# Attention scores from fp32 q and k in four 32-row strips

## The chip, the cores and the metric

One Trainium2 chip; the program runs on 1 core. The metric is the time of one execution in device microseconds. The comparison is of two kernels that compute the same.

## The reference

Four layers run one after another over 2 batches of 1024 tokens with 128 features, in fp32: an FFN of small units, attention with rotary position (16 heads of 8), the same FFN again, a mixture of 8 experts, a two-way Mamba2 layer and the experts again, each on a layer-normalised input and added to the residual `x`. What matters here is the attention:

```python
q, k = _rope(q), _rope(k)                      # (b, t, 16 heads, 8)
scores = jnp.einsum('bhqd,bhkd->bhqk', q, k) / math.sqrt(D)
w = jax.nn.softmax(scores, axis=-1)
out = jnp.einsum('bhqk,bhkd->bhqd', w, v)
```

## The kernel before

The program has two stages. The first holds the first FFN of both batches, the attention, the second FFN of batch 0 and the routing of its tokens; the second holds the experts and Mamba. The change lies in the first stage (class `Attention` and `ffn_and_attention`), whose five engines each follow an order written out by hand, with semaphores between them.

**Attention.** The work is 16 blocks (`BLOCKS`, 2 batches x 4 groups of four heads x 2 halves of the queries), each of 16 units (8 key tiles x 2 pairs of heads): 256 units. A unit is two score matmuls into two PSUM banks (`scores`, line 545), one exponential over both banks on ScalarE (`exp`, line 553), and two products with v (`weigh`, line 566), which are four strips of 32 columns over two units. There are three pairs of score banks (`SB`) and four buffers for the exponentials (`PB`). A score matmul waits for the exponential three units before it, an exponential for the product four units before it. At the end of a block VectorE copies the sums out (`finish`, line 583), PE transposes them (`turn`, line 574), and VectorE divides and adds to `x`.

**q and k.** Projections (line 331) are followed by a bias and the rotation on VectorE (`rope`, lines 348 and 354). To get fp32-like scores from bf16 matmuls, q and k are split in three bf16 parts (`leading`, `middle`, `rests`, `last`, lines 380 to 397), stored to DRAM (`store`, lines 404 and 406), and loaded per group of heads as 96 rows that hold all pairs of parts (`load_heads`, lines 519 and 520). Three of the rows hold a shift, zero as a rule (`load_shift`, line 532). Whether a shift is needed at all (the general path, `shift_sync`, `shift_tensor`, `shift_vector`) is read by the engines from a flag that VectorE works out from the greatest q and k of a batch (`peak_of`, `bound_factors`, `bound_flag`).

**Order around it.** PE works through 256 units; at unit w it issues the scores of w and, at even w, the products of w-4 and w-3, so that scores of an odd and the next even unit stand together. Beside them, at fixed units, stands the side work: at unit 5 the transposition of the block before, outputs and projections of the FFNs, transpositions of normalised tiles, q/k/v of batch 1 in blocks 4 and 5, logits and counts of the routing. Side products go through one PSUM bank. VectorE does the side work's share between two `finish`: units of the FFN (`add`), statistics, an inverse root by iteration (`invert`), `normalise`. Before the first score PE does the v products, the transpositions 4 and 5 and the projection of the second FFN. SP issues the setup loads, then the stores and loads of batch 0, and behind the loads of the second head group `setup.clear`: eight DMAs that fill the experts' tables in DRAM with zeros (lines 230 and 231, 9.6 MB). Line 703 clears the shift's rows. POOL has fills and additions, and at the end 16 scatter DMAs of the routing (line 1244).

Of the kernel before, what the change touches and what calls it, by code (L numbers as in the profile page):

```python
# [16 lines left out]
P = 128  # L17
# [11 lines left out]
PARTS = 3  # L29
HG = 4  # L30
HGROUPS = HEADS // HG
QK_ROWS = PARTS * PARTS * HD
QK_PAD = 96
# [13 lines left out]
def host_constants():  # L47
# [8 lines left out]
    c["rope_sin"] = np.tile(np.repeat(sin, 2, axis=0) * sign[:, None], (HEADS, 1))  # L56
    c["head_of_row"] = np.kron(np.eye(HEADS, dtype=np.float32), np.ones((HD, 1), np.float32))
# [138 lines left out]
class Setup:  # L196
# [39 lines left out]
    def vector(self, dve):  # L236
        nc, core = self.core.nc, self.core
        nc.vector.memset(core.eps[:], LN_EPS).then_inc(self.set, 1)
        nc.vector.memset(core.wout[0:M, 1, :], 0.0).then_inc(self.set, 1)
        nc.vector.memset(core.wout[M:P, 0, :], 0.0).then_inc(self.set, 1)  # L240
# [27 lines left out]
class Attention:  # L268
# [3 lines left out]

    def __init__(self, core, name):
        nc = core.nc
        self.core, self.name, self.ctx = core, name, core.early
        dram = lambda n, shape, dt: nc.dram_tensor(f"{name}_{n}", shape, dt).ap()
        self.q_parts = dram("q_parts", (B, HEADS, PARTS, HD, T), BF16)
        self.k_parts = dram("k_parts", (B, HEADS, 2 * PARTS - 1, HD, T), BF16)  # L280
        self.shift = dram("shift", (B, HEADS, PARTS, T), BF16)
# [3 lines left out]
        self.loads = [("w_qkv", self.w[:], d["w_qkv"]), ("b_qk", self.b_qk[:], d["b_qk"]), ("rope_cos", self.cos[:], d["rope_cos"]),  # L285
                      ("rope_sin", self.sin[:], d["rope_sin"]), ("b_v", self.b_v[:], d["b_v"].to_broadcast([P, D])),
                      ("head_of_row", self.head_of_row[:], d["head_of_row"])]
        core.await_together("w_qkv", self.loads[:1])
        core.await_together("attention", self.loads[1:])

    def open(self, ctx):
# [3 lines left out]
        psum = lambda n, shape: ctx.enter_context(nc.psum_tensor(f"{name}_{n}", shape, F32))  # L295
        self.v = sb("v", [P, TILES, HEADS, 32])
        self.q = [sb(f"q{i}", [QK_PAD, HG, T], BF16) for i in range(2)]
        self.k = [sb(f"k{i}", [QK_PAD, HG, T], BF16) for i in range(2)]
# [3 lines left out]
        self.work = sb("work", [P, 8, GT])  # L302
        self.t_cos, self.t_sin, self.rot, self.rest = (self.work[:, 2 * i:2 * i + 2, :] for i in range(4))
        self.parts = sb("parts", [D, 2, PARTS, T], BF16)
        self.zero = sb("zero", [P, 1, T // 4], BF16)
        self.peaks, self.peak, self.bound_rows = sb("peaks", [D, 2, GROUPS]), sb("peak", [D, 2, B]), sb("bound_rows", [D, B])
        self.bound, self.flag = sb("bound", [1, B]), sb("flag", [1, B], I32)
        self.top, self.top_rest = sb("top", [P, HG, TPB]), sb("top_rest", [P, HG, TPB])
        self.top_parts = sb("top_parts", [P, PARTS, HG, TPB], BF16)
        self.ps_s, self.ps_av = psum("ps_s", [P, self.SB, 2, BANK]), psum("ps_av", [P, BANK])  # L310
        self.ps_side = psum("ps_side", [P, 1, BANK])
        self.v_filled, self.zeroed, self.shift_clear, self.padded = (sem(n) for n in ("v_filled", "zeroed", "shift_clear", "padded"))
        self.qk_done, self.v_done, self.v_read, self.qk_read, self.rot_done = (sem(n) for n in ("qk_done", "v_done", "v_read", "qk_read", "rot_done"))
        self.part0, self.rest_done, self.part1, self.part2 = (sem(n) for n in ("part0", "rest_done", "part1", "part2"))
        self.peaked, self.rows_done, self.bound_done, self.flagged, self.scratch = (
            sem(n) for n in ("peaked", "rows_done", "bound_done", "flagged", "scratch"))
        self.landed = [sem(f"heads{i}") for i in range(2)]
# [3 lines left out]
        self.shifting = [{n: sem(f"shift{b}_{n}") for n in ("free", "landed", "scored", "maxed", "own", "split", "stored")} for b in range(B)]  # L321
# [3 lines left out]
    def project(self, pe, side, i):  # L325
# [3 lines left out]
        def qk(s):  # L329
            bank = side.take(pe, ("qk", i, s), self.qk_read, 4 * i + s + 1)  # L330
            nc.tensor.matmul(bank, self.w[:, s, :], xT[:, i * GT:(i + 1) * GT], start=True, stop=True).then_inc(self.qk_done, 1)

        def v():
            bank = side.take(pe, ("v", i), self.v_read, i + 1)
# [6 lines left out]

    def rope(self, dve, side, i):
        nc = self.core.nc
        at = slice((i % 2) * GT, (i % 2) * GT + GT)
# [6 lines left out]
        if i:  # L351
            dve.wait_ge(self.rest_done, 2 * i)
        for k in range(2):
            nc.vector.tensor_tensor(self.rot[:, k, :], self.t_cos[:, k, :], self.t_sin[:, k, :], ALU.add).then_inc(self.rot_done, 1)  # L354
# [10 lines left out]
    def peak_of(self, dve, i):  # L365

        nc = self.core.nc
        dve.wait_ge(self.rot_done, 2 * i + 2)
        nc.vector.tensor_reduce(self.peaks[:, :, i:i + 1], self.rot, AX_X, ALU.max, apply_absolute_value=True).then_inc(self.peaked, 1)

    def columns(self, i):
        return slice((i % 2) * GT, (i % 2) * GT + GT)

    def leading(self, eng, copy, i):

        if i >= 2:
            eng.wait_ge(self.scratch, 16 * (3 * PARTS - 1))
# [9 lines left out]
    def rests(self, dve, i):  # L387
        if i:
            dve.wait_ge(self.part2, 2 * i)
# [1905 lines left out]
```

## Time and profile before

| | us |
|---|---|
| median of 3 runs | 933.51 (931.54 to 933.57) |
| profiled execution | 926.35 |
| its span, first to last instruction | 924.6 |
| PE busy | 798.8 (86%) |
| ScalarE busy | 533.0 (58%) |
| VectorE busy | 517.4 (56%) |
| POOL busy | 331.4 (36%) |
| first and last exponential of the attention | 78.35 and 355.5 |

The stage with the attention is the first 359 us of the span. A share of busy time is a mean over stages; what a change in one stage is worth is read from the waits in that stage. Rows of a timeline say when an instruction (or a run of equal ones) started, how long it took, and in brackets how long the engine was idle before it and what released it. A matmul's end is modelled, so the next one can start before it; starts are better to work with.

### The profile page before, as it was taken

What the parts mean: (1) busy time and instruction counts of PE and PEld (TensorE: products, weight loads), DVE (VectorE), ACT (ScalarE), POOL (GpSimd) and SP (SyncE); (2) the same over time, 40 slices, a digit from 0 to 9 for tenths busy, and PEclk for the clock granted to TensorE, in tenths of its full rate; (3) what the DMA queues carried; (4) which work ended last, traced back from release to release, by engine and by line L of the source; (5) the groups of instructions that cost most, each with busy time, mean ns of one, the idle gap of its engine ahead of it and who ended that gap; (6) DMA issues with size and microseconds to landing.
All of it is one profiled execution on the core that took longest, in us unless ns stands there. A gap on an engine that the chain in (4) does not pass through costs nothing. (4 is left out here: it accounts for less than half of the span.)

```text
span 924.6 us, 14117 instructions
## 1 busy us (share of the span) xinstructions
PE 798.8 (86%) x4712; PEld 456.6 (49%) x4712; DVE 517.4 (56%) x1383; ACT 533.0 (58%) x813; POOL 331.4 (36%) x326
## 2 busy tenths in 40 slices
PE   1446999999999997999988987898998877999992
PEld 0321232322223322676665655676776765777771
DVE  6877241432355413873356568999789955433341
ACT  3426988799898896752255464754746323433330
POOL 8310000110100061237532367567766550474332
PEclk9967999999999998999999999899999997999997
DMA  7539982043022011011310010000000010121212
GB/s 258 156 107 183 215 172 53 1 119 79 3 51 54 1 47 27 21 36 54 108 30 19 16 51 1 1 2 1 1 1 1 20 55 16 38 72 49 77 48 80
DMA packets 63682, 53.74 MB, mean 58 GB/s; under 512 B 10268, under 2 KB 53777, under 8 KB 63352
## 3 DMA queue, kind: packets, MB, share of 16 engines
q1 hardware_dynamic: 57876, 43.45, 19.9%
q0 software_dynamic: 5120, 8.68, 2.9%
q10 hardware_dynamic: 612, 0.69, 0.4%
q8 instruction: 39, 0.64, 0.3%
q14 instruction: 35, 0.29, 0.1%
HBM read 28.84 MB, written 25.05 MB: 58 GB/s over the span
## 5 line engine op out<-in xcount | busy, mean ns | idle before, releaser
L553 ACT ACTIVATE attn_p<-attn_ps_s 128x1024 f32<-128x1024 f32 x256 | 248.6, 1021 | 37.1 <-PE attn_ps_av L566 24.6
L545 PE MATMUL attn_ps_s<-attn_q,attn_k 96*128 96x512 bf16 x512 | 139.9, 386 | 7.9 <-DMA attn_q<-attn_shift 7.9
L566 PE MATMUL attn_ps_av<-attn_p,attn_v 128*32 128x512 f32 x1024 | 137.4, 606 | 0.0
L1310 PE MATMUL ps_main<-moe_xsT,moe_w 128*128 128x320 f32 x384 | 120.1, 457 | 3.9 <-DVE moe_hid L1330 3.7
L1340 PE MATMUL ps_main<-moe_w,moe_hid 128*128 128x128 f32 (+3 forms) x768 | 119.7, 293 | 3.1 <-ACT mb_y L1349 3.1
L1340 PEld LDWEIGHTS ps_main<-moe_w,moe_hid 128*128 128x128 f32 (+3 forms) x768 | 96.2, 174 | 29.2 <-issue 9.7
L545 PEld LDWEIGHTS attn_ps_s<-attn_q,attn_k 96*128 96x128 bf16 x512 | 40.4, 98 | 139.8 <-ACT attn_p L553 100.2
L1330 DVE TENSOR_TENSOR moe_hid<-moe_act_h,ps_main 128x320 f32<-128x320 f32 (+1 forms) x128 | 62.0, 486 | 78.1 <-PE ps_main L1310 57.2
L1320 ACT ACTIVATE moe_act_h<-ps_main 128x320 f32<-128x320 f32 (+1 forms) x128 | 54.9, 433 | 85.0 <-PE ps_main L1310 53.5
L1244 POOL DMA_INDIRECT moe_slots<-rows,moe_scatter_at x64 | 63.0, 984 | 99.3 <-DVE moe_scatter_at L1234 80.7
L1310 PEld LDWEIGHTS ps_main<-moe_xsT,moe_w 128*128 128x128 f32 x384 | 71.2, 196 | 35.2 <-issue 8.2
L1356 POOL DMA_INDIRECT moe_rows<-moe_y,moe_dest x48 | 46.3, 965 | 114.2 <-ACT moe_y L1349 102.0
L1606 DVE SCALAR_TENSOR_TENSOR mb_act<-mb_padded,mb_taps,mb_act 128x1024 f32<-128x1024 f32 x48 | 68.5, 1431 | 2.2 <-ACT mb_act L1597 1.5
L583 DVE COPY attn_mixed<-attn_ps_av 128x512 f32<-128x512 f32 x16 | 11.1, 691 | 91.8 <-PE attn_ps_av L566 91.8
L1637 PE MATMUL ps_main<-mb_incl,mb_cut 128*128 128x128 f32 x256 | 38.1, 294 | 15.5 <-POOL mb_cut L1624 13.3
L1283 DVE COPY moe_xsT<-ps_main 128x320 f32<-128x320 f32 x32 | 15.7, 491 | 58.1 <-PE ps_main L1274 57.9
L566 PEld LDWEIGHTS attn_ps_av<-attn_p,attn_v 128*32 128x32 f32 x1024 | 20.4, 108 | 55.5 <-issue 37.3
L1010 POOL TENSOR_TENSOR x_sb<-x_sb,bout_half 128x1024 f32<-128x1024 f32 x4 | 9.4, 2348 | 104.3 <-DVE rows L964 101.2
L1624 POOL TENSOR_TENSOR mb_cut<-mb_strict,mb_a 128x512 f32<-128x512 f32 x32 | 43.9, 1373 | 0.1
L1661 ACT ACTIVATE mb_e_seg<-ps_main 128x512 f32<-128x512 f32 x32 | 19.1, 596 | 40.6 <-PE ps_main L1637 40.3
L1637 PEld LDWEIGHTS ps_main<-mb_incl,mb_cut 128*128 128x128 f32 x256 | 32.9, 201 | 17.7 <-POOL mb_cut L1624 14.3
L380 POOL CAST attn_parts<-attn_work 128x512 bf16<-128x512 f32 x4 | 3.0, 768 | 106.6 <-DVE attn_work L354 106.6
(238 smaller groups left out, 1316.3 us busy)
## 6 DMA issues: line engine op xcount, KB each, us to landing
moe_slots<-zeros SPq DMA_DIRECT2D x4, 1380.0 KB, 19.5
moe_w<-in_w SPq DMA_DIRECT2D x3, 1536.0 KB, 11.8
attn_k<-attn_k_parts SPq DMA_DIRECT2D x24, 192.0 KB
moe_xs<-moe_slots SPq DMA_DIRECT2D x32, 138.0 KB, 2.2
moe_rows<-zeros SPq DMA_DIRECT2D x4, 1024.0 KB, 16.1
moe_back<-moe_rows SPq DMA_DIRECT2D x16, 256.0 KB, 3.6
attn_q<-attn_q_parts SPq DMA_DIRECT2D x21, 192.0 KB
attn_k_parts<-attn_parts SPq DMA_DIRECT2D x10, 256.0 KB, 3.1
```

Of the source, the lines that this page charges most:

```text
L545: ins = self.core.nc.tensor.matmul(self.ps_s[:, w % self.SB, j, :], self.k[i % 2][:, h, kt * P:(kt + 1) * P], self.q[i % 2][:, h, half * B ...
L553: self.core.nc.scalar.activation(self.p[:, w % self.PB, :, :].rearrange("p a n -> p (a n)"), self.ps_s[:, w % self.SB, :, :].rearrange("p ...
L566: ins = self.core.nc.tensor.matmul(self.ps_av[32 * h:32 * h + 32, :], self.v[:, b * TPB + kt, hg * HG + h, :], self.p[:, w % self.PB, j, : ...
L1244: nc.gpsimd.indirect_dma_start(self.slots[r], bass.IndirectOffsetOnAxis(self.scatter_at[:, b, k, j:j + 1], 0), self.row_of[:, b * TPB + j, ...
L1310: self.core.nc.tensor.matmul(ps[:, w % 2, 0:CAP], wt[:, e, c * P:(c + 1) * P], self.xsT[:, u % 2, :], start=True, stop=True).then_inc(self ...
L1320: self.core.nc.scalar.activation(self.act_h[into, w % 2, :], self.ps_h1[rows, w % 2, 0:CAP], ACT.Silu).then_inc(self.silu_done, 1)
L1330: self.core.nc.vector.tensor_tensor(self.hid[rows, u % 2, c, :], self.act_h[rows, w % 2, :], bank[rows, w % 2, 0:CAP], ALU.mult)\
L1340: ins = self.core.nc.tensor.matmul(self.ps_y[0:n, s * D:(s + 1) * D], self.hid[rows, u % 2, c, c0:c0 + n], self.w2[rows, u % E_, c, :], st ...
L1356: self.core.nc.gpsimd.indirect_dma_start(self.rows[u // E_], bass.IndirectOffsetOnAxis(self.dest[0:n, u % self.OUT, s:s + 1], 0), self.y[u ...
L1606: ins = self.core.nc.vector.scalar_tensor_tensor(out, src, tap, out, ALU.mult, ALU.add)
L1624: self.core.nc.gpsimd.tensor_tensor(self.cut[:, g % 2, :, :], self.strict[:, di, :].unsqueeze(1).to_broadcast([P, NH, P]), self.a[:, n, di ...
L1637: ins = nc.tensor.matmul(self.ps_seg[:, hh * P:(hh + 1) * P], self.cut[:, g % 2, hh, :], self.incl[:, di, :], start=True, stop=True)
```

## The change

The parts in DRAM go. q and k stay in SBUF as fp32 `[128, ...]`, a head's 8 features in 8 rows. For a group `m` the four heads that lie in the four strips of 32 rows are taken together: q is used as it is, and of k a copy is made in which all rows but those of the group are zero (`mask_first` on ScalarE for group 0 of batch 0, `mask_group` on POOL for the seven others, two instructions each). A score matmul then has 32 rows, fp32, and the four of two units lie in four strips. Whether the general path is needed is worked out once from the weights (`square_weights`, `sum_rows`, `bound_rows`, `sum_heads`, `raise_flag`) during the first FFN, for both batches.

```diff
 def scores(self, pe, w):
         if u == 0:
-            pe.wait_ge(self.landed[i % 2], 16 * self.LOADS * (i // 2 + 1))
+            pe.wait_ge(self.rot_done, 2 * (2 * b + half) + 2)
+            if half == 0:
+                pe.wait_ge(self.shift_in, b * HGROUPS + m + 1)
+        if half == 0 and u in (0, TPB):
+            self.await_keys(pe, b, m, u // TPB)
...
-            ins = self.core.nc.tensor.matmul(self.ps_s[:, w % self.SB, j, :], self.k[i % 2][:, h, kt * P:(kt + 1) * P],
-                                             self.q[i % 2][:, h, half * BANK:(half + 1) * BANK], start=True, stop=True)
+            i = 2 * pair + j
+            rows = slice(i * STRIP, (i + 1) * STRIP)
+            ins = self.core.nc.tensor.matmul(self.ps_s[:, w % self.SB, j, :], self.k[rows, b, m, kt * P:(kt + 1) * P],
+                                             self.q[rows, b, half * BANK:(half + 1) * BANK], start=True, stop=True)
```

The scores of two units are now issued together, behind the products. Two v products, the transpositions 4 and 5 and the projection of the second FFN move behind the first scores; other side work moves to earlier units, the counts to a later one:

```diff
 @block.tensor
+                a.sum_rows(pe, early)
+                a.sum_heads(pe, early)
...
-                    v()
...
-                a.bound_sums(pe, early, 0)
-                for i in (4, 5):
-                    norm.turn(pe, i)
-                pe.wait_ge(a.v_read, 2)
-                pe.wait_ge(a.flagged, 1)
+                    take_v.append(v)
                 a.shift_tensor(pe, 0)
-                first_ffn[1].project(pe)
...
-                    if w < TOTAL:
-                        a.scores(pe, w)
-                    if w % 2 == 0 and w >= BEHIND:
-                        a.weigh(pe, w - BEHIND)
-                        a.weigh(pe, w - BEHIND + 1)
+                    if w % 2 == 0:
+                        if w >= BEHIND:
+                            a.weigh(pe, w - BEHIND)
+                            a.weigh(pe, w - BEHIND + 1)
+                        if w < TOTAL:
+                            a.scores(pe, w)
+                            a.scores(pe, w + 1)
+                    if w < 2:
+                        take_v[w]()
...
+                    if n == 0 and u in (8, 10):
+                        norm.turn(pe, 4 + (u - 8) // 2)
+                    if (n, u) == (0, 12):
+                        first_ffn[1].project(pe)
...
                     n -= LAST
-                    if (n, u) in ((2, 8), (2, 10)):
-                        norm.turn(pe, 8 + (u - 8) // 2)
-                    if (n, u) == (2, 13):
+                    if n == 1 and u in (12, 14):
+                        norm.turn(pe, 8 + (u - 12) // 2)
+                    if (n, u) == (2, 6):
                         ffn.project(pe)
-                    if (n, u) in ((5, 8), (5, 9)):
-                        ffn.output(pe, u - 8)
-                    if (n, u) in ((5, 15), (6, 1)):
-                        norm.turn(pe, n + 5)
-                    if (n, u) == (6, 8):
+                    if n == 4 and u in (6, 8):
+                        ffn.output(pe, (u - 6) // 2)
+                    if n == 5 and u in (7, 9):
+                        norm.turn(pe, 10 + (u - 7) // 2)
+                    if (n, u) == (6, 6):
+                        pe.wait_ge(norm.ready, 12)
                         moe.logits(pe, 0)
-                    if (n, u) == (7, 1):
+                    if (n, u) == (7, 7):
                         moe.counts(pe, 0)
 @block.sync
                 setup.sync(sp)
-                sp.wait_ge(a.zeroed, 1)
...
-                a.store(sp, 0)
...
+                setup.clear(sp)
+                for b in range(B):
+                    a.shift_sync(sp, b)
 @block.vector
                 setup.biases(dve, ch)
+                a.square_weights(dve)
...
-                for h in range(0, 13):
+                for h in range(0, 5):
                     first_ffn[1].add(dve, h)
...
                     if n == 0:
+                        for h in range(5, 13):
+                            first_ffn[1].add(dve, h)
+                    if n == 1:
                         for h in range(13, INNER):
                             first_ffn[1].add(dve, h)
...
+                    if n == 2:
                         norm.invert(dve, ch, 6)
...
                     if n == LAST + 3:
-                        for h in range(9, INNER):
+                        for h in range(13, INNER):
                             ffn.add(dve, h)
-                    if n == LAST + 4:
                         for i in (0, 1):
                             ffn.finish(dve, i)
                             norm.stats_of(dve, ch, 10 + i)
+                    if n == LAST + 4:
                         norm.invert(dve, ch, 10)
```

Where the flag is not raised, all that is left of the general path on SP is this, behind `setup.clear`:

```python
flag = self.flag_of(sp, "sp")
...
with sp.If_eq(flag, 0):
    sp.sem_inc(self.shift_in, HGROUPS)
```

On ScalarE the casts, the copies 4 and 5 and three q loads give way to `mask_first`; the copies go to VectorE. PSUM is one tensor of 8 banks, of which the projections of batch 0 use all.

## Rows read from the trace of the kernel before

**Rows 1.** The page's groups: line engine op, out<-in xcount | busy, mean ns | idle before

```profile
L553 ACT ACTIVATE attn_p<-attn_ps_s 128x1024 f32<-128x1024 f32 x256 | 248.6, 1021 | 37.1 <-PE attn_ps_av L566 24.6
...
L1624 POOL TENSOR_TENSOR mb_cut<-mb_strict,mb_a 128x512 f32<-128x512 f32 x32 | 43.9, 1373 | 0.1
```

**Rows 2.** Timeline of PE (start us, us), the products of two units, three pairs apart

```profile
124.24 1.07 PE L566 MATMUL attn_ps_av<-attn_p,attn_v 128*32 128x512 f32 x8
...
130.14 1.06 PE L566 MATMUL attn_ps_av<-attn_p,attn_v 128*32 128x512 f32 x8
```

**Rows 3.** Timelines of PE and ScalarE, the first scores and exponentials

```profile
77.28 4.45 PE L545 MATMUL attn_ps_s<-attn_q,attn_k 96*128 96x512 bf16 x10 [7.86 <-DMA attn_q<-attn_shift]
...
78.35 3.77 ACT L553 ACTIVATE attn_p<-attn_ps_s 128x1024 f32<-128x1024 f32 x4 [7.49 <-PE attn_ps_s L545]
...
78.35 1.02 ACT L553 ACTIVATE attn_p<-attn_ps_s 128x1024 f32<-128x1024 f32 x1 [7.49 <-PE attn_ps_s L545]
```

**Rows 4.** Timeline of SP, what its queue issues (start us, us held)

```profile
30.77 0.71 SPq L703 DMA_DIRECT2D attn_shift<-attn_zero  x1
...
66.08 1.94 SPq L520 DMA_DIRECT2D attn_k<-attn_k_parts  x3
69.24 0.29 SPq L532 DMA_DIRECT2D attn_q<-attn_shift  x1
...
72.34 0.61 SPq L230 DMA_DIRECT2D moe_slots<-zeros  x1
...
86.31 5.88 SPq L230 DMA_DIRECT2D moe_slots<-zeros  x1
...
115.54 4.88 SPq L231 DMA_DIRECT2D moe_rows<-zeros  x1
120.46 7.36 SPq L519 DMA_DIRECT2D attn_q<-attn_q_parts  x1
```

**Rows 5.** The clear of moe_rows to landing; DMA share and GB/s of five microseconds

```profile
DMA to landing us min/median/max: 15.4/16.1/23.2
...
35.00:40.00 5.00, 1.00 0.21 58
```

**Rows 6.** Timeline of VectorE, the last two additions of batch 0's rotations

```profile
55.58 1.29 DVE L354 TENSOR_TENSOR attn_work<-attn_work 128x512 f32<-128x512 f32 x2
```

**Rows 7.** Timeline of PE, a pair with a transposition in it

```profile
206.34 1.07 PE L566 MATMUL attn_ps_av<-attn_p,attn_v 128*32 128x512 f32 x8
...
207.78 0.60 PE L574 MATMUL attn_ps_side<-ident,attn_mixed 128*128 128x128 f32 x4
...
208.74 1.07 PE L566 MATMUL attn_ps_av<-attn_p,attn_v 128*32 128x512 f32 x8
```

**Rows 8.** Timeline of PE, one fp32 product of 512 columns and what follows it

```profile
153.00 1.02 PE L331 MATMUL attn_ps_side<-norm_xT,attn_w 128*128 128x512 f32 x2
153.86 0.60 PE L545 MATMUL attn_ps_s<-attn_q,attn_k 96*128 96x512 bf16 x2
```

**Rows 9.** Timeline of PE in the second stage, from 128 rows to 64

```profile
835.39 0.50 PE L1340 MATMUL ps_main<-moe_w,moe_hid 128*128 128x128 f32 x3
...
835.61 0.58 PE L1340 MATMUL ps_main<-moe_w,moe_hid 128*128 128x128 f32 x2
...
835.82 0.48 PE L1340 MATMUL ps_main<-moe_w,moe_hid 64*128 64x128 f32 x2
...
836.03 0.58 PE L1340 MATMUL ps_main<-moe_w,moe_hid 64*128 64x128 f32 x2
```

**Rows 10.** Timeline of VectorE: behind a turn, two adds, an inverse root, eight normalisations

```profile
99.89 0.26 DVE L586 RECIPROCAL attn_rden<-attn_ps_side 128x16 f32<-128x16 f32 x1 [2.20 <-PE attn_ps_side L574]
...
100.71 0.54 DVE L1044 TENSOR_SCALAR attn_work<-attn_work,w_sb,minus_b 128x512 f32<-128x512 f32 x1
...
101.95 0.54 DVE L1044 TENSOR_SCALAR attn_work<-attn_work,w_sb,minus_b 128x512 f32<-128x512 f32 x1
...
125.53 0.17 DVE L944 TENSOR_SCALAR norm_std<-norm_mv 128x8 f32<-128x8 f32 x1
...
127.87 2.14 DVE L964 TENSOR_SCALAR rows<-x_sb,norm_mv,norm_rstd 128x128 f32<-128x128 f32 x8
```

More of the change, by code:

```diff
@@ L301, in open @@
         self.rden, self.scaled = sb("rden", [P, GROUP, HG]), sb("scaled", [P, GROUP, HG, HD])
[L302 to L312, printed above, removed]
+        self.work = sb("work", [P, 7, GT])
+        self.t_cos, self.t_sin = (self.work[:, 2 * i:2 * i + 2, :] for i in range(2))
@@ new lines, in sum_rows, with bound_rows @@
+    def sum_rows(self, pe, side):
+        pe.wait_ge(self.squared, 2)
+        pe.wait_ge(self.one_set, 1)
+        bank = side.take(pe, "row_sums", self.rows_done, 1, 7)
+        for k in range(2):
+            ins = self.core.nc.tensor.matmul(bank[:, k:k + 1], self.squares[:, k, :], self.one[:], start=True, stop=True)
+        ins.then_inc(self.rows_summed, 1)
+    def bound_rows(self, dve, side):
+        dve.wait_ge(self.squared, 2)
+        dve.wait_ge(self.rows_summed, 1)
+        self.core.nc.vector.scalar_tensor_tensor(self.row_sums[:], side.of("row_sums")[:, 0:2], 9.0 / 8.0 * D, self.b_squares[:], ALU.mult, ALU.add)\
+            .then_inc(self.rows_done, 1)
@@ L412, in bound_factors, with sum_heads, raise_flag @@
+    def sum_heads(self, pe, side):
+        self.core.landed(pe, "head_of_row")
+        pe.wait_ge(self.rows_done, 1)
+        bank = side.take(pe, "head_sums", self.heads_read, 1, 7)
+        for k in range(2):
+            ins = self.core.nc.tensor.matmul(bank[0:1, k * HEADS:(k + 1) * HEADS], self.row_sums[:, k:k + 1], self.head_of_row[:], start=True, stop=True)
+        ins.then_inc(self.heads_summed, 1)
+    def raise_flag(self, dve, ch, side):
         nc = self.core.nc
-        dve.wait_ge(self.peaked, 2 * (b + 1))
@@ new lines, in shift_tensor @@
+            for n in range(HEADS * TPB):
+                (m, i), j = divmod(n // TPB, HG), n % TPB
+                rows = slice(i * STRIP, (i + 1) * STRIP)
+                if n >= 2:
+                    pe.wait_ge(sems["maxed"], n - 1)
+                for half in range(2):
+                    ins = nc.tensor.matmul(ps[:, n % 2, half * BANK:(half + 1) * BANK], self.q[rows, b, j * P:(j + 1) * P],
+                                           self.k[rows, b, m, half * BANK:(half + 1) * BANK], start=True, stop=True)
+                ins.then_inc(sems["scored"], 1)
@@ L541, in scores @@
+        if w == 2:
+            pe.wait_ge(self.qk_read, 8)
         if w >= self.SB:
```

388 lines of the change are left out of this document (155 added, 233 removed).

## Prediction

> **What bounds the kernel now.** I read the page first: it names the costliest groups, and the exponential of line 553 stands at the top with 256 instructions of 1021 ns and idle time that PE's weigh (line 566) ends [rows 1]. ScalarE therefore waits for TensorE in this stage. The timeline of PE says how: in undisturbed stretches one pair of units (four score matmuls of line 545, then four products of line 566 as eight instructions) follows the other without a gap, and three pairs take 130.14 - 124.24 = 5.90 us, 1.967 us a pair [rows 2]. ScalarE alone could go faster: its first four exponentials take 3.77 us with 1.02 for one, so they follow each other every 0.92 us, 1.84 us a pair [rows 3]. There are 128 pairs, so the stage is 252 us of pairs, and every matmul of side work comes on top: a pair with a transposition of line 574 in it takes 208.74 - 206.34 = 2.40 us, 0.44 more [rows 7]. The stage begins at 77.28, after PE has waited 7.86 us for a DMA [rows 3]. So three things set its end: when the scores start, how long a pair is, and what PE does or waits for in between. Nothing behind the stage changes, and whatever it gains or loses goes to the end one for one.
>
> **The start.** The change removes the stores of bf16 parts, the loads of head groups and the wait of 7.86 us. Without them the rotations would be ready early: the last one ends at 55.58 + 1.29 = 56.9 [rows 6], and the new kernel drops two subtractions a rotation and the peaks ahead of it. But the first score also waits for `shift_in`, which SP raises in `shift_sync(0)`, and SP comes to that only behind `setup.clear`, which now stands right behind the setup loads. Clearing is eight DMAs. SP's issue of them is held back while they run: from 72.34 to 120.46, 48.1 us, and the six from 86.31 on take 34.15 us, 5.69 each [rows 4]. SP is free about 11 us before the last has landed (115.54 + 16.1 = 131.6) [rows 4, 5]. In the new kernel clearing starts at about 31 in the queue and can move data once the setup loads are out, about 36: from 35 to 40 the engines are busy 0.21 of 5 us [rows 5]. Eight times 5.69 is 45.5 us, plus some 2 us to land: 83.5, less 11.1 is 72.4. Reading the flag and branching costs SP 1.2 us: the three loads of `attn_k` end at 66.08 + 1.94 = 68.02, the next DMA is issued at 69.24 [rows 4]. The first score is at 73.6 against 77.28: **-3.6 us**. Bounds: 31 + 34.2 + 1.2 = 66.4 (the first two DMAs taken at once, -10.9), 31 + 48.1 + 1.2 = 80.3 (+3.0). Behind that wait on PE stand the v products, the transpositions 4 and 5 and the projection of the second FFN; VectorE waits for the v products. All that lay beside the loads is pushed into the stage. ScalarE's eight casts become two masked copies, POOL gets fourteen masking operations, nearest 1373 ns each [rows 1]; POOL is idle there, the six of batch 0 are needed two blocks later, so they cost nothing. The squares and the flag of the weight bound lie ahead of the rotations, under SP's wait.
>
> **The length of a pair.** The four products of line 566 go to four column strips and run at once: eight instructions, 0.43 us a pass, in 1.07 us [rows 2]. The new scores are fp32 in four strips of 32 rows, each to a bank of its own. No row shows row strips. Lower end: they run at once like the column strips; then two passes, 0.86 us as for one fp32 product of 512 columns [rows 8], replace four bf16 passes, whose 0.97 us with the switch leaves about 0.86 too. Upper end: one after another, a rival below. I take "at once", the nearest row being the same engine with the same dtype and length. On top: a change of the tile form stops the hidden weight load. In the second stage 128-row fp32 matmuls follow each other every 0.11 us; the first 64-row one starts 0.21 after the last 128-row one, and the next 0.21 behind it [rows 9]: 0.10 for the switch, which before and after have twice a pair, and 0.10 for a 128-column fp32 load that nothing covers. So 2.07 a pair. Then the order: both score units now come together behind the weigh, and the second waits for the first exponential of the pair before. From a start of scores: 0.10 + 0.86 + 0.16 (a record outlasts its pass by 1.02 - 0.86 [rows 8]) to the exponential, 1.02 for that [rows 3], 2.14 to the second half of the next scores; 2.07 from there: two pairs in 4.21, 2.11 a pair. I take 2.10: 128 x 0.133 = **+17.0 us**; bounds 0 (load hidden) and 128 x 0.19 = +24.
>
> By the Trainium skill (TensorEngine Tiling (Array Packing), Key Properties) changing the tiling mode drains TensorE; the rows agree with their 0.10 us, and the sum has this already.
>
> **What PE gets to do in the stage.** Two transpositions of 0.44 [rows 7], a projection and two v products of about 0.86 each [rows 8]: **+3.5 us**, bounds 0 (they fill the gap in which the first exponentials run) and 7 (each twice as long, PE having just stood idle). Side work stood beside scores of its own form; now it stands between row and column strips: a switch more (0.10) and a load uncovered (0.10) [rows 9] for 43 pieces (turns, norms, projections, outputs, q/k/v, logits, counts): 0 to 8.6, half of it: **+4.3**.
>
> **What comes late.** VectorE is free 0.8 us after the reciprocal starts, some 1.4 us after the turn at unit 5 [rows 10, 7]. An `add` takes 1.24, the inverse root 2.34, one normalisation 1.07 [rows 10]. Block 11: PE comes to the output of unit 6 a turn and a pair after the turn starts, 2.5 us; VectorE's last three adds end at 1.4 + 3.7 = 5.1: a wait of 2.6. Block 2, unit 8: 5.1 against 4.6, 0.5. Blocks 3 and 12, unit 7: root and norm end at 4.8, PE is there at 2.5: 2.3 each. PE's queue is in order, so scores and weighs stand behind each: **+7.7**, bounds 0 and 10. Scatter's 16 DMAs begin six units later than now; the stage's end moves further than that, so they stay covered.
>
> **Sum.** -3.6 + 17.0 + 3.5 + 4.3 + 7.7 = +28.9. The profiled execution took 926.35 (span 924.6 and 1.75 around it), so it would be 955.3. It lies 7.2 below the median of the three runs, 933.51; against that the forecast is **962.4 us**. With the terms part way to their bounds this case holds +12 to +46, 945 to 980.
>
> **Rivals.** *Strips that load one after another.* If the four strips' loads of 0.10 don't overlap, the last strip starts three loads later and the pair is 2.07 + 0.30 = 2.37: 128 x 0.40 = 52 in place of 17, +64, 997 us. For: one strip form in rows 9 shows its load bare. Against: the column strips start within one pass of 0.43 [rows 2]. By the Trainium skill (TensorE: Matmul & The Clock Gate, Measured speedup vs the span model) four row strips gained 3.07 times; an estimate by that is 1.30 passes for one, 0.26 a pair, 33 more than the forecast. *No overlap at all*: four products of 0.86 in place of one, 2.58 a pair more, 330 us on top of the forecast, 1292; against it speaks that line 566 overlaps. *Faster.* SP isn't held: its queue takes all eight clears at once, as it took the first (0.61 us [rows 4]). Scores then start at about 55, -22; with pairs as now and the 15.5 of side work and late waits that is -6.5, 927 us, and down to -22, 911, if those are covered. It decides where a pair stays under 2.02 (6.5 over 128 is 0.05). Against: 48.1 us of SP's time in the trace. *Without effect on the general path*: if the weight bound raised the flag, 128 score rounds a batch would run; but with weights of standard deviation 0.02 a row sums to 9/8 x 128 x 128 x 0.0004 = 7.4, a head to 59, and 59 x 59 = 3,480 stands against 40 x 40 x 8 = 12,800; I give it nothing.
>
> **The numbers.** Forecast 0.58, loads in turn 0.17, no overlap 0.05, SP not held 0.20. What a measurement of this kernel can tell from no change is about 0.3%, 2.8 us. Of the 0.20, 0.13 is faster by more, 0.05 within, 0.02 slower. So faster 0.13, same 0.05, slower 0.82. The range 927 to 1000 holds the forecast, the loads in turn, and the part of SP not held that gains no more than 6.5; about 0.17 is outside.
>
> **What would show it.** Right: SP's last clear issue ends near 72 and PE's first score follows within 2 us; score matmuls of four strips start within some 0.03 us; pairs of 2.05 to 2.15; PE waits of 2 to 3 us for VectorE in blocks 3, 11 and 12. Wrong: first scores before 60 (SP not held), pairs of 2.3 and more or starts 0.1 apart (loads in turn), pairs under 2.0, or no late waits.

## The result and the profile after

The changed kernel takes 977.97 us (median of ten runs, 972.73 to 982.11) against 932.68 (ten runs, 929.12 to 935.23): 1.0484 times as long, 95% interval 1.0456 to 1.0512, or 45.3 us more. The prediction said +28.9. The profiled execution took 971.15 (span 969.3), 44.8 more than the one of before. Ratios, here and below, leave out executions in a slow state, more than 1.5% above the fastest of the same kernel; the medians keep them.

Where they went, by the first and the last rows of TensorE's products. The columns of a timeline are start, duration, engine, line, operation, and in brackets the idle time before it and its releaser. The kernel before:

```profile
81.66 1.49 PE L566 MATMUL attn_ps_av<-attn_p,attn_v 128*32 128x512 f32 x8
...
354.95 2.67 PE L566 MATMUL attn_ps_av<-attn_p,attn_v 128*32 128x512 f32 x16
```

The kernel after, the same stretch with its first scores:

```profile
74.19 2.09 PE L526 MATMUL attn_ps<-attn_q,attn_k 32*128 32x512 f32 x8 [25.59 <-issue]
76.21 3.07 PE L332 MATMUL attn_ps<-attn_w,norm_xT 128*128 128x128 f32 x16
...
80.28 1.06 PE L549 MATMUL attn_ps<-attn_p,attn_v 128*32 128x512 f32 x8
...
397.57 3.15 PE L549 MATMUL attn_ps<-attn_p,attn_v 128*32 128x512 f32 x16
```

| stretch | before | after | difference |
|---|---|---|---|
| to the first score [rows 3] | 77.28 | 74.19 | -3.1 |
| first score to first product | 4.38 | 6.09 | +1.7 |
| first product to the last but one pair's | 273.29 | 317.29 | +44.0 |
| from there to the end of the execution | 571.40 | 573.58 | +2.2 |

Nearly all of it lies in the third line; the other three come to 0.8 together. The pair first, undisturbed, where [rows 2] showed 1.967:

```profile
104.44 1.14 PE L526 MATMUL attn_ps<-attn_q,attn_k 32*128 32x512 f32 x8
105.51 1.07 PE L549 MATMUL attn_ps<-attn_p,attn_v 128*32 128x512 f32 x8
106.50 1.31 PE L526 MATMUL attn_ps<-attn_q,attn_k 32*128 32x512 f32 x8
107.75 1.06 PE L549 MATMUL attn_ps<-attn_p,attn_v 128*32 128x512 f32 x8
...
109.81 1.07 PE L549 MATMUL attn_ps<-attn_p,attn_v 128*32 128x512 f32 x8
```

Products follow each other after 2.24 and 2.06 us in turn, 4.30 to 4.31 for two pairs: at most 2.155 a pair in place of 1.967. The eight instructions of a pair's scores take 1.14 or 1.31; in the longer row the second unit started 0.18 after the first. In undisturbed stretches that is every second pair, and where side work stands in a pair, it takes the place of this delay: in all, 46 of the 128 pairs have it, and in the others both units start together. ScalarE says why: four exponentials from 105.61, four from 109.92, so the first of a pair starts 1.17 after its scores (105.61 - 104.44). It ends 1.02 later, at 106.63, when TensorE has come to the next scores at 106.50 already.

```profile
105.61 4.00 ACT L534 ACTIVATE attn_p<-attn_ps 128x1024 f32<-128x1024 f32 x4 [0.71 <-PE attn_ps L526]
109.92 4.01 ACT L534 ACTIVATE attn_p<-attn_ps 128x1024 f32<-128x1024 f32 x4 [0.30 <-PE attn_ps L526]
```

Then the waits. TensorE's list for the stage (line waited for, us in total, times, longest) holds the four that the prediction placed, two for normalised rows and two for the FFN's sums, and two that it did not: one for an exponential, and one of 1.2 us for which the list names no releaser:

```profile
PE attn_ps L920 <- DVE rows L912: 4.6, 2, 2.3
PE attn_ps L1013 <- DVE attn_work L1002: 3.3, 2, 2.8
PE attn_ps L549 <- ACT attn_p L534: 2.4, 1, 2.4
PE attn_ps L549 <- issue: 1.2, 1, 1.2
```

The last one stands at the first products of block 1, which wait until VectorE has copied out the sums of block 0 (`av_read`). VectorE comes to that copy only behind five additions of the FFN, 1.50 us after the products of block 0 had ended, where it does so after 0.10 in the blocks that follow; TensorE goes on 0.10 after the copy's end:

```profile
100.00 0.68 DVE L566 COPY attn_mixed<-attn_ps 128x512 f32<-128x512 f32 x1
...
100.79 1.06 PE L549 MATMUL attn_ps<-attn_p,attn_v 128*32 128x512 f32 x8 [1.21 <-issue]
```

Without it these products would have followed their scores at 98.44 + 1.07 = 99.51, so it costs 1.3 us. It is there in every run below that has strips, as none of the edits moves those additions.

Behind the wait in block 11, TensorE did not go on as before. Its timeline, and the windows around block 3's wait (146.06, 2.31 us) and this one; the last three values of a window row, behind the busy times of the five engines, are the granted clock, the DMA share and GB/s:

```profile
307.65 2.04 PE L1013 MATMUL attn_ps<-wout_sb,attn_work 128*128 128x128 f32 x8 [2.76 <-DVE attn_work L1002]
309.63 1.94 PE L549 MATMUL attn_ps<-attn_p,attn_v 128*32 128x512 f32 x8
311.49 2.09 PE L526 MATMUL attn_ps<-attn_q,attn_k 32*128 32x512 f32 x8
```

```profile
144.00:146.00 2.00, 0.00 (x0) 0.00 (x0) 1.73 (x9) 1.73 (x2) 0.00 (x0) 1.00 0.00 0
146.00:148.00 2.00, 1.94 (x12) 0.62 (x12) 1.63 (x6) 0.00 (x0) 0.00 (x0) 0.66 0.00 0
148.00:150.00 2.00, 2.00 (x12) 0.52 (x8) 0.00 (x0) 0.00 (x0) 0.00 (x0) 0.50 0.00 0
150.00:152.00 2.00, 2.00 (x20) 0.67 (x16) 0.69 (x1) 1.56 (x2) 0.00 (x0) 0.99 0.03 8
...
310.00:312.00 2.00, 2.00 (x12) 0.51 (x8) 1.68 (x9) 0.00 (x0) 0.00 (x0) 0.50 0.00 0
...
330.00:334.00 4.00, 1.69 (x16) 0.58 (x12) 3.62 (x16) 1.94 (x2) 0.00 (x0) 1.00 0.00 0
```

The products of 1.07 take 1.94 there, the scores 2.09: a granted clock of 0.50, the lower of the two levels (1.2 GHz), behind waits of 2.76 and 2.31 us. Around the wait in block 12, also 2.31 us (last row), it stayed at 1.00. So a late wait can cost more than its idle time, and the experiments have to say how much.

### The profile page after: what moved, and what is told of

It is laid out like the page before. It is cut to its first block and busy times, and to the rows that moved or that the text cites. A ratio compares the mean times of both kernels' runs of the same rounds, so it can differ in the third digit from the quotient of the medians.

```text
span 969.3 us, 15064 instructions
## 1 busy us (share of the span) xinstructions
PE 832.8 (86%) x5228; PEld 467.5 (48%) x5228; DVE 500.7 (52%) x1365; ACT 528.0 (54%) x805; POOL 321.9 (33%) x327
## 3 DMA queue, kind: packets, MB, share of 16 engines
q0 software_dynamic: 5120, 8.68, 2.7%
## 5 line engine op out<-in xcount | busy, mean ns | idle before, releaser
L534 ACT ACTIVATE attn_p<-attn_ps 128x1024 f32<-128x1024 f32 x256 | 248.1, 1021 | 98.5 <-PE attn_ps L526 92.7
L526 PE MATMUL attn_ps<-attn_q,attn_k 32*128 32x512 f32 x1024 | 156.5, 650 | 25.6 <-issue 25.6
L549 PE MATMUL attn_ps<-attn_p,attn_v 128*32 128x512 f32 x1024 | 139.0, 612 | 3.7 <-ACT attn_p L534 2.4
L526 PEld LDWEIGHTS attn_ps<-attn_q,attn_k 32*128 32x128 f32 x1024 | 48.5, 185 | 133.8 <-issue 77.5
L566 DVE COPY attn_mixed<-attn_ps 128x512 f32<-128x512 f32 x16 | 11.1, 691 | 105.0 <-PE attn_ps L549 105.0
L549 PEld LDWEIGHTS attn_ps<-attn_p,attn_v 128*32 128x32 f32 x1024 | 20.4, 108 | 83.1 <-ACT attn_p L534 51.3
L376 POOL TENSOR_SCALAR attn_k<-attn_k_all,attn_mask 128x512 f32<-128x512 f32 x14 | 10.8, 786 | 146.9 <-DVE attn_k_all L354 146.9
```

The costliest lines, as they stand in the source:

```text
L526: ins = self.core.nc.tensor.matmul(self.ps_s[:, w % self.SB, j, :], self.k[rows, b, m, kt * P:(kt + 1) * P], self.q[rows, b, half * BANK:( ...
L534: self.core.nc.scalar.activation(self.p[:, w % self.PB, :, :].rearrange("p a n -> p (a n)"), self.ps_s[:, w % self.SB, :, :].rearrange("p ...
L549: ins = self.core.nc.tensor.matmul(self.ps_av[32 * i:32 * i + 32, :], self.v[:, b * TPB + kt, HGROUPS * i + m, :], self.p[:, w % self.PB, ...
```

## The experiments

Ten kernels, one of them twice, each run beside the kernel before on the same chip. Ratios are to the kernel before; the changed kernel stands at 1.0484.

**1. Does the clear gate the start?** SP's order alone:

```diff
-                setup.clear(sp)
-                for b in range(B):
-                    a.shift_sync(sp, b)
+                a.shift_sync(sp, 0)
+                setup.clear(sp)
+                a.shift_sync(sp, 1)
```

> SP takes shift_sync of batch 0 ahead of the clear; nothing else changes. Theory (SP's clear is what the first score waits for): the first score comes as soon as the first half of batch 0 is rotated and masked, which the changed kernel's trace shows at 47.5, behind the last q/k projection at 48.6: at 49 to 52 in place of 74.19, and the whole stage moves with it, 22 to 25 us off the time (-2.3 to -2.6% of it), since nothing in the stage waits for the clear before the scatter at its end. Rival (other work binds right behind the gate, VectorE's side work or the clear running beside the first blocks): the first score comes early, but the last exponential moves by less than 15 us. Rival of the prediction (SP's order does not matter): first score stays near 74.

Measured: 956.78 us, ratio 1.0197 (1.0102 to 1.0291). The first score moves from 74.19 to 48.91, right behind the last projection:

```profile
39.79 9.19 PE L326 MATMUL attn_ps<-norm_xT,attn_w 128*128 128x512 f32 x15
48.91 1.14 PE L526 MATMUL attn_ps<-attn_q,attn_k 32*128 32x512 f32 x8
50.48 2.05 PE L332 MATMUL attn_ps<-attn_w,norm_xT 128*128 128x128 f32 x16 [0.43 <-DVE attn_work L347]
52.46 1.13 PE L526 MATMUL attn_ps<-attn_q,attn_k 32*128 32x512 f32 x4
57.46 2.08 PE L526 MATMUL attn_ps<-attn_q,attn_k 32*128 32x512 f32 x4 [3.88 <-issue]
59.47 1.94 PE L549 MATMUL attn_ps<-attn_p,attn_v 128*32 128x512 f32 x8
```

The clear was the gate. But the last exponential starts only 17.4 earlier (381.17 against 398.59), short of the 22 that the theory gave: between 52.46 and 57.46 stands a gap that nothing in the trace releases, and the first product comes 10.6 after the first score.

**2. What is that gap?** On top of run 1, SP waits until 16 units are scored before it clears:

```diff
                 a.shift_sync(sp, 0)
+                sp.wait_ge(a.scored, 16)
                 setup.clear(sp)
```

> As the run with SP's flag ahead of the clear, but SP also waits for 16 scored units before it begins to clear. In that run TensorE stood 3.88 us without a releaser between 53.6 and 57.46, though the exponential it needed had ended at 54.2, and went on at a clock of 0.5; the first product came 10.6 us after the first score in place of 6.1. Theory (TensorE's instructions were late, their loads queueing behind the clear's packets): the gap goes, the first product comes by 56, and the time falls by another 3 to 4 us, to about 953. Rival (the gap is TensorE's own start-up, or the table load and the first exponentials): first product still near 59.5, time as in that run.

Measured: 948.53 us, ratio 1.0217 (1.0167 to 1.0266). The times do not separate the two, as the intervals overlap; the trace does:

```profile
51.55 1.13 PE L526 MATMUL attn_ps<-attn_q,attn_k 32*128 32x512 f32 x4
53.39 1.13 PE L526 MATMUL attn_ps<-attn_q,attn_k 32*128 32x512 f32 x4 [0.71 <-ACT attn_p L534]
54.44 1.06 PE L549 MATMUL attn_ps<-attn_p,attn_v 128*32 128x512 f32 x8
```

The second half of these scores now starts when its exponential ends, and the first product comes 6.4 after the first score. TensorE's branch over the general path of batch 0 agrees: its sequencer records 8.68 us for it in run 1, beside the clear, and 3.34 here. What came late is code: the DMA view of run 1 from 54.5 to 56.02 holds one load of it, 16 KB, in the middle of the gap,

```profile
q8 instruction: 1, 0.02, 5.9%
```

and here that queue loads nothing between 45 and 54.3. The branch shows the same: its load starts 6.15 us behind the branch's start in run 1 and 0.99 here, and in both the branch ends 1.4 us after the load has; in the gap, too, TensorE goes on 1.4 us after it.

**3. What do the late waits cost in all?**

```diff
-                    if n == 2 and u in (8, 10):
-                        first_ffn[1].output(pe, (u - 8) // 2)
-                    if (n, u) in ((3, 7), (3, 9)):
-                        norm.turn(pe, 6 + (u - 7) // 2)
+                    if n == 2 and u in (10, 12):
+                        first_ffn[1].output(pe, (u - 10) // 2)
+                    if (n, u) in ((3, 11), (3, 13)):
+                        norm.turn(pe, 6 + (u - 11) // 2)
...
-                    if n == 4 and u in (6, 8):
-                        ffn.output(pe, (u - 6) // 2)
-                    if n == 5 and u in (7, 9):
-                        norm.turn(pe, 10 + (u - 7) // 2)
+                    if n == 4 and u in (10, 12):
+                        ffn.output(pe, (u - 10) // 2)
+                    if n == 5 and u in (11, 13):
+                        norm.turn(pe, 10 + (u - 11) // 2)
```

> Outputs of block 2 at units 10 and 12 (were 8, 10), transpositions of block 3 at 11 and 13 (were 7, 9), outputs of block 11 at 10 and 12 (were 6, 8), transpositions of block 12 at 11 and 13 (were 7, 9): all behind what VectorE has ready. Theory (a late wait costs its idle time and, where the clock falls behind it, the slow stretch too): the four waits of 0.52, 2.31, 2.76 and 2.31 us go, and with them the stretches at a clock of 0.5 in blocks 3 and 11: block 3 from 22.6 to about 18.9, block 11 from 25.5 to about 19.5, block 12 from 21.2 to 18.9, block 2 by 0.5, together -12 to -13 us (-1.3%). Rival (only the idle time counts): -7.9 us. Rival (what comes behind is then late in turn): less than 4 us.

Measured: 969.67 us, ratio 1.0391 (1.0331 to 1.0451). No wait for VectorE's sums or rows is left in the stage's side work. From first product to first product, block 2 takes 19.81 (20.54 in the changed kernel), block 3 18.81 (22.62), block 11 19.80 (25.51), block 12 18.81 (21.18): 12.6 us less, where the idle time was 7.9. The time shows 8 of the 12.6; the traced execution lost 2.8 again at the branch of run 4 (block 7 takes 23.06 for 20.25) and started 3.95 later (78.14 against 74.19), and the other executions have no trace. Of the 4.7 beyond the idle time, some 4.4 lie in blocks 3 and 11, the two behind whose waits the clock fell.

That this is the clock shows in run 2, which has block 3's wait as the changed kernel has it:

```profile
120.08 0.66 PE L921 MATMUL attn_ps<-ident,rows 128*128 128x128 f32 x4 [2.31 <-DVE rows L913]
120.66 1.06 PE L549 MATMUL attn_ps<-attn_p,attn_v 128*32 128x512 f32 x8
```

The same 2.31 us, and the clock stayed at 1.00: the product takes 1.06 and not 1.94, and the block 21.02 and not 22.62. So 1.6 us of block 3 belong to the clock, and in one execution it falls there, in another not.

**4. The unforeseen wait.** The branch at the start of batch 1 is left out on TensorE (the general path of batch 1 with it):

```diff
-                    if (n, u) == (LAST + 1, 0):
-                        a.shift_tensor(pe, 1)
```

> PE's branch over the general path of batch 1 is left out (the general path of batch 1 is gone from PE; its flag is not raised here). Theory (TensorE's 2.38 us without work between blocks 7 and 8 is the branch of 3.45 us over a body written out as 256 matmuls): the gap goes, -2.4 us. Rival (it waits for an exponential, as the releaser in the trace says): the gap and the time stay, 0.

Measured: 976.15 us, ratio 1.0432 (1.0371 to 1.0492). The time alone does not tell 2.4 us; the trace does. In the changed kernel:

```profile
237.55 0.61 PE L526 MATMUL attn_ps<-attn_q,attn_k 32*128 32x512 f32 x4
240.54 1.07 PE L549 MATMUL attn_ps<-attn_p,attn_v 128*32 128x512 f32 x8 [2.38 <-ACT attn_p L534]
```

Without the branch the products of that place follow each other after 2.07 and 2.24 us, and block 7 takes 17.81 in place of 20.25. The exponentials that these products need had ended at 237.90 (two from 235.96 on, 1.94 us), so the releaser that the trace names is not the cause; the sequencer's branch took 3.45 us from 237.04, and the DMA view of 237 to 241 holds one load of code, 16 KB:

```profile
q8 instruction: 1, 0.02, 1.7%
```

The branch of before at the same place took 0.21 us. There the body is a loop over 64 matmuls, here 256 are written out. By the Trainium skill (Runtime: NRT & Kernel Launch, Instruction fetch mechanics) a taken branch to code outside what has been fetched must first load it by DMA; the trace agrees, with 3.45 us.

**5. The pair: does the exponential hold it?** The exponential takes 384 of 512 columns; a quarter of the weights is left out.

```diff
-            self.core.nc.scalar.activation(self.p[:, w % self.PB, :, :].rearrange("p a n -> p (a n)"),
-                                           self.ps_s[:, w % self.SB, :, :].rearrange("p a n -> p (a n)"), ACT.Exp, scale=float(HD) ** -0.5)
+            self.core.nc.scalar.activation(self.p[:, w % self.PB, :, 0:384],
+                                           self.ps_s[:, w % self.SB, :, 0:384], ACT.Exp, scale=float(HD) ** -0.5)
```

> The exponential takes 384 of the 512 columns of each bank; the last quarter of the weights is left out (set to 1 once), all matmuls stay. Theory (the pairs alternate between 2.07 and 2.24 because the second unit's scores wait for the first exponential of the pair before; TensorE alone needs 2.07): undisturbed pairs are 2.07 throughout, and the time falls by 0.085 for some 100 pairs, 8 to 11 us, with perhaps 1 to 3 more behind the late waits, where the exponentials of a refilled pipeline stand on the path. Rival (the 0.17 in every second pair is TensorE's own, loads or switches): pairs stay at 2.155 in the mean and the time within 3 us.

Measured: 971.49 us, ratio 1.0418 (1.0358 to 1.0477). Every undisturbed pair is 2.07:

```profile
109.01 1.07 PE L549 MATMUL attn_ps<-attn_p,attn_v 128*32 128x512 f32 x8
110.01 1.14 PE L526 MATMUL attn_ps<-attn_q,attn_k 32*128 32x512 f32 x8
111.08 1.06 PE L549 MATMUL attn_ps<-attn_p,attn_v 128*32 128x512 f32 x8
...
113.14 1.06 PE L549 MATMUL attn_ps<-attn_p,attn_v 128*32 128x512 f32 x8
```

TensorE's own path is 2.07; the exponential adds 0.17 to every second undisturbed pair. In all 128 pairs both units now start together, so the 46 longer ones of the changed kernel cost 46 x 0.17 = 7.8 us. First to last product is 9.0 shorter (309.5 in place of 318.5); the blocks behind the waits (3, 7 and 11) had their slow clock for other lengths in the two executions, which is about what remains of the 9.0. The median fell by 6.5, less than the 8 to 11 expected: not each pair carries the wait.

**6. What TensorE's 2.07 holds.** As run 5, and each score matmul takes 64 of its 128 keys (half of the scores are left out, old values stand there):

```diff
-self.ps_s[:, w % self.SB, j, :], self.k[rows, b, m, kt * P:(kt + 1) * P],
+self.ps_s[0:P // 2, w % self.SB, j, :], self.k[rows, b, m, kt * P:kt * P + P // 2],
```

> As the run with the short exponential, whose undisturbed pairs are 2.07, but a score matmul takes 64 of its 128 keys as weights; half of the scores are left out (old values are taken), the columns streamed stay 512. Theory (of the pair's 2.07, 0.10 is one 128-column weight load that nothing covers, 1.71 four passes and 0.18 two switches): the load halves and pairs are 2.01 to 2.02. Rival (both passes' loads are bare): 1.96. Rival (loads are hidden, the strips' passes are longer than 0.43 by themselves): 2.07 as before.

Measured (one execution, 957.98 us): pairs of 2.01, 0.053 less.

```profile
104.87 1.06 PE L549 MATMUL attn_ps<-attn_p,attn_v 128*32 128x512 f32 x8
...
106.88 1.07 PE L549 MATMUL attn_ps<-attn_p,attn_v 128*32 128x512 f32 x8
```

The second pass of the scores starts 0.533 after the first in run 5 and 0.480 here, so all of the 0.053 lies between the two passes: half a load, and a whole one of 0.107 a pair is bare there. By the Trainium skill (TensorE: Matmul & The Clock Gate, LDWEIGHTS) the time of a load goes by its columns and not by its rows; the run agrees as to the columns, with 0.053 less for half of them; the rows are 32 in both.

**7. Is it the order of the scores?** The kernel before with the new order:

```diff
-                    if w < TOTAL:
-                        a.scores(pe, w)
-                    if w % 2 == 0 and w >= BEHIND:
-                        a.weigh(pe, w - BEHIND)
-                        a.weigh(pe, w - BEHIND + 1)
+                    if w % 2 == 0:
+                        if w >= BEHIND:
+                            a.weigh(pe, w - BEHIND)
+                            a.weigh(pe, w - BEHIND + 1)
+                        if w < TOTAL:
+                            a.scores(pe, w)
+                            a.scores(pe, w + 1)
```

> The kernel before, with its bf16 scores of two units issued together behind the products, as the changed kernel does. Theory (the pair of 2.155 comes from the strips: both units' scores end together and the first exponential of the pair before is 0.17 late for that; with scores one after another the second has 0.43 more): pairs stay at 1.97, time within 3 us of before. Rival (the order alone brings the wait): pairs of 2.05 to 2.15, +10 to +24 us.

Measured: 932.64 us, ratio 1.0022 (0.9986 to 1.0057), pairs of 1.97:

```profile
104.65 1.06 PE L566 MATMUL attn_ps_av<-attn_p,attn_v 128*32 128x512 f32 x8
...
106.62 1.06 PE L566 MATMUL attn_ps_av<-attn_p,attn_v 128*32 128x512 f32 x8
```

Order alone costs nothing; the wait comes only with the strips, whose two units end together. Strips in the order of before were not run.

**8. Could before have started earlier?** The kernel before with the weight bound, and the shift's rows ahead of the stores. The methods `square_weights` to `raise_flag` come from the changed kernel and replace the peaks; the order on SP:

```diff
-                a.store(sp, 0)
                 sp.wait_ge(a.padded, 4)
-                a.load_heads(sp, 0)
-                a.shift_sync(sp, 0)
                 sp.wait_ge(a.shift_clear, 16)
-                a.load_shift(sp, 0)
+                with a.spared(sp, 0):
+                    a.load_shift(sp, 0)
+                a.store(sp, 0)
+                a.load_heads(sp, 0)
+                a.shift_sync(sp, 0, load=True)
```

> The kernel before, with the general path chosen by the weight bound as in the changed kernel (the peaks go from VectorE, the flag is there early), and the shift's rows of the first head group loaded ahead of the stores where the flag is not raised; the strips and the order are as before. Theory (the first score waits 7.86 us for a load of rows that are zero, which SP issues only behind the flag): the first score moves from 77.3 to some 70 to 72, when the loads of q and k land, and the time falls by 5 to 7 us (-0.6 to -0.8%). Rival (the loads of q and k land no earlier than the shift's rows): within 2 us of before.

Measured: 931.26 us, ratio 0.9981 (0.9946 to 1.0016). The theory fell. The shift's rows are issued at 38.65, and the first score still comes at 76.59, now released by a load of k:

```profile
76.59 4.20 PE L568 MATMUL attn_ps_s<-attn_q,attn_k 96*128 96x512 bf16 x10 [8.67 <-DMA attn_k<-attn_k_parts]
```

The releaser in [rows 3] was only the last of several loads that land together. The trip through DRAM sets that start, not the flag.

**9. All four repairs.** Runs 1 to 4 in one kernel, twice:

> The changed kernel with all four edits: SP's flag first, the clear behind 16 units, the eight late side pieces moved back, no branch for batch 1 on PE (the general path of batch 1 is gone from PE). Theory (the costs add): 978 - 21 (gate) - 3 (calm) - 10 to 12.6 (late pieces) - 2.4 to 5 (branch) = 937 to 942; still slower than the kernel before by about 1%, since the 128 pairs at 2.155 in place of 1.967 remain (+24). Rival (VectorE or the clear becomes the bound once the stage is compressed): 945 or more.

> The kernel with the four edits once more, beside the mixed one on one chip. Theory: 934 to 935, 0.2 to 0.5% over the kernel before, pairs of 2.07 and 2.24 in turn. No rival is tested; it is the base for the difference to the mixed kernel.

Measured: 934.65 us, ratio 1.0038 (1.0005 to 1.0070), and 934.12, ratio 1.0044 (1.0006 to 1.0082). The costs add, and a little more than expected is won: 43 of the 45 us. What is left is a start 29.6 us earlier than before, paid for by the longer pairs and the dearer side work among them.

**10. Strips where they win, bf16 where it wins.** Blocks 0 and 1 take strips; meanwhile the parts of the other groups go through DRAM, and the 14 blocks from there on run as in the kernel before. The general path is left out.

```diff
+            if n < 2:
+                ins = self.core.nc.tensor.matmul(self.ps_s[:, w % self.SB, j, :], self.k[rows, keys], self.q[0][rows, queries], start=True, stop=True)
+            else:
+                ins = self.core.nc.tensor.matmul(self.ps_s[:, w % self.SB, j, :], self.kb[g % 2][:, i, keys], self.qb[n % 2][:, i, :], start=True, stop=True)
```

> The kernel with the four edits (flag first, calm clear, late pieces, no branch), but strips only for the first head group of batch 0 (blocks 0 and 1); from block 2 on bf16 parts through DRAM as in the kernel before, with loads of q by block and of k by group, the casts on POOL, the general path left out altogether. Theory (the strips' worth is the early start, their price the 0.19 of every pair): the start stays near 48, blocks 0 and 1 as with the four edits, and pairs of blocks 2 to 15 return to 1.97; 112 times 0.188 is 21, so 914 in place of 934.7, about 2% under the kernel before. Rival (the stores, loads and additional subtractions come late for block 2 at 92, or the clear holds them up): a wait of 5 us or more ahead of block 2 or 4, and 920 to 935.

Measured: 910.89 us, ratio 0.9794 (0.9737 to 0.9850): faster than both, by 1.5 to 2.6% against the kernel before. The start came at 51.52, 3 us later than expected, and a block with one turn is back at 16.16. The general path would add something to it, which no run shows. The hand-over, without a wait for a load:

```profile
92.16 1.07 PE L536 MATMUL attn_ps<-attn_p,attn_v 128*32 128x512 f32 x8
93.16 1.04 PE L514 MATMUL attn_ps<-attn_qb,attn_kb 96*128 96x512 bf16 x4
94.13 1.18 PE L536 MATMUL attn_ps<-attn_p,attn_v 128*32 128x512 f32 x8
```

## Why the prediction was right or wrong, point by point

The sign and the places came out, and most of the mechanisms; the size did not: 28.9 forecast, 44.8 in the profiled execution. The 977.97 lies within 945 to 980, but near its end. By terms (126 pairs lie between the rows of the first table):

| term | forecast | found | from |
|---|---|---|---|
| start | -3.6 | -3.1 | 74.19 against 77.28 |
| pair, TensorE's own path | +13.2 | +12.6 | 126 x (2.07 - 1.97) |
| pair, wait for the exponential | +3.8 | +7.8 | 46 x 0.17, run 5 |
| late waits that were placed | +7.7 | +12.6 | run 3 |
| late wait for VectorE's copy | none | +1.3 | rows at 100.00 and 100.79 |
| side work moved in, switches | +3.5, +4.3 | +9.0 | 1.7 and the 7.3 left in the stage |
| branch over written-out code | none | +2.4 | run 4 |
| behind the stage | 0 | +2.2 | first table, not explained |

The forecast's 17.0 for a pair is parted here at its 2.07: 128 x 0.103 and 128 x 0.03. The line of the side work is what the others leave.

**The start** held, by its reason: run 1 takes SP's order away and the start goes to 48.9. SP's last issue ended where the sum put it:

```profile
30.80 0.59 SPq L230 DMA_DIRECT2D moe_slots<-zeros  x1
...
67.56 4.84 SPq L231 DMA_DIRECT2D moe_rows<-zeros  x1
```

That is 72.40. It is not a fixed time: in runs 3 to 6, which leave it alone, the first score came at 78.14, 77.87, 77.63 and 74.09, so over many executions the term is nearer to zero, and that it was hit to half a microsecond in the profiled one is in part luck. And the rival "SP not held" had its start wrong, 55 in place of 49: the first score needs only the first half of the rotations, which ended at 47.3 in the changed kernel, and the prediction went by the second.

**The pair.** TensorE's path of 2.07 was right: two passes of scores at once and one bare load, which stands between them (runs 5 and 6); what is left of the scores' 1.07, about 0.1, was forecast as a switch. The coupling was in the working too, but with 0.16 from the pass's end to the exponential and nothing behind it, 4.21 for two pairs. The trace has 1.17 where the sum had 1.12, and another 0.05 from the exponential's end to TensorE: two semaphore hops of 0.05, so 4.31 for two pairs, and 0.17 for the longer one in place of 0.07. Over 46 longer pairs the hops are 4.6 us. That only 46 and not 64 pairs are longer, as side work takes the place of the wait, was not in the sum and hides part of this. The bound of +24 held.

**Strips in turn** and no overlap fell: four strips take 1.07 from their first start to the next instruction's, where one product of 512 columns takes 0.86 [rows 8], so 3.2 times the rate of one after another. The Trainium skill's 3.07 (TensorE: Matmul & The Clock Gate, Measured speedup vs the span model) is near; the estimate put its 0.26 on top of load and switch, which this 1.07 has in it.

**Side work.** A pair with a turn takes 2.65 after (from 100.79 to 103.44; 0.58 over 2.07) and 2.40 to 2.41 before ([rows 7]; 0.44 over 1.97): a turn costs 0.14 more, where the forecast allowed 0 to 0.20 for a switch and a load and took 0.10. So the reason held, and the half was too little. A block with one turn agrees: 17.63 after and 16.17 before, 1.46 more, which is 8 x 0.10 for the pairs, 3 x 0.17 for the longer ones among them and 0.14 for the turn; in run 5 it takes 17.12, without the 3 x 0.17. Of the moved work, the two v products stand between the first scores and the first products: 3.07 us, at a granted clock of 0.50, as TensorE had stood 25.59 us; in run 2 they take 2.05.

**What comes late** was placed well: 2.6, 0.5, 2.3 and 2.3 forecast, 2.76, 0.52, 2.31 and 2.31 in the trace. The step that failed is pricing a wait at its idle time: run 3 gives 12.6 back, as the clock fell behind two of them. And the list was one short: the copy of block 0 behind VectorE's additions, 1.3 us.

**The general path** was priced at nothing while its flag is down. Its matmuls cost nothing; stepping over them costs TensorE 2.4 us, and 4 to 5 in blocks where the clock falls behind it too (block 7 takes 22.10 in run 1, 17.81 in run 4).

The last 2.2 us lie behind the stage in code that did not change; from one traced execution to another that part takes 571.4 to 578.8 us, and no run here was made to explain it.

## What to carry to other kernels

Where a resource is claimed by strips that end together, count the loop that leads through the other engine and back, with every semaphore hop, and not each engine's busy time: two hops of 0.05 us were 4.6 us here. Then count the turns of the loop in which other work stands in its place. Price a late wait by the block with it and without it, as the clock can fall behind it. And where a new form is dear in the steady state but early to start, use it for the first blocks only, while the cheaper form's data is on its way.

## What the runs showed of the hardware that was not expected

A branch over a long body costs the time to load the code behind it: 3.45 us on TensorE for 256 written-out matmuls, 0.21 for a loop. The branch ended 1.4 us after that load, in runs 1 and 2 and in the changed kernel alike. Beside the clear's DMAs the same kind of branch took 8.68 us, as its load started late, and the first pairs stood 3.9 us for their code. After one and the same wait of 2.31 us the granted clock fell to 0.50 in one execution and stayed at 1.00 in another.
